# An audio tower of two attention layers: eight slots of probabilities, two slots of query rows, one norm ahead of the experts, the last blocks one by one

## The edit

- `probs` has eight slots instead of six.
- The query rows `qp` hold two parts instead of three; a part's rows are written only once the last scores of the part that used the slot are made.
- The second norm ahead of the experts goes: the variance that it would find is put into the first one's square root (v(1+eps)+eps^2), and the experts' first product reads the same transposed rows as the gate.
- The token stage scans backwards first, then the first 250 tokens forwards, then the rest. The bias comes as one row and is spread over the partitions by a product with ones.
- The last group of heads of the last part works through block 4's keys (five chunks of 125 queries) and then block 5's (six chunks). The denominators are spread by a product with `own_sum`, the sums are divided where they are, and they go straight into the output product, whose weights lie spread over 32-row bands (`wo_heads`, eight more small loads). `turnlast` and `aolast` go.
- In the last two blocks the rounding works on centred rows, not on normed ones, and the inverse deviation is worked out beside it on GpSimd.
- All lists of the order table are new. The end of TensorE's list is shown.

```diff
-RING = 6
+RING = 8
-BY_VECTOR = {(0, 0), (0, 2), (1, 0), (1, 1), (2, 0), (3, 0), (4, 1)}
+BY_VECTOR = {(0, 0), (0, 2), (1, 0), (1, 1), (3, 0), (4, 1)}
+def chunks_of(layer, p, g):
+    if (layer, p, g) == LAST_GROUP:
+        return [(kb, 0, TB) for kb in KEYS[p] if kb <= BP * p] + [(kb, TB, TB) for kb in KEYS[p]]
+    return [(kb, TP - n, n) for kb in KEYS[p] for n in (TB if kb == BP * p + 1 else TP,)]
+def q_slot(layer, p):
+    return (layer * NP + p) % 2
+def last_scores(layer, p):
+    before = divmod(layer * NP + p - 2, NP)
+    return score_steps(*before, NG - 1, len(chunks_of(*before, NG - 1)) - 1)[-1]
...
-        norm(2, p, ("apply", 1, p))
         for half in range(2):
-            add(("w1", p, half), ("xt", 2, p), ("mask", p), ("bias1",), ("b2",), ("picks",))
+            add(("w1", p, half), ("xt", 1, p), ("mask", p), ("bias1",), ("b2",), ("picks",))
...
 # the end of PE's list
-scores:1:2:3:1:0 ffn:0 scores:1:2:3:1:1 values:1:2:3:0
-scores:1:2:3:2:0 scores:1:2:3:3:0 values:1:2:3:1 scores:1:2:3:3:1 wofirst:4 scores:1:2:3:4:0 qt:1
-scores:1:2:3:4:1 values:1:2:3:2 values:1:2:3:3 scores:1:2:3:5:0 scores:1:2:3:5:1 ffn:1 values:1:2:3:4
-values:1:2:3:5 wofirst:5 turnlast:4 turnlast:5 aolast:4 aolast:5 wolast:4 wolast:5 qtlast:4 ffnlast:4 qtlast:5
-ffnlast:5
+scores:1:2:3:1:0 values:1:2:2:5 scores:1:2:3:2:0 scores:1:2:3:3:0 aofirst denfirst scores:1:2:3:4:0
+values:1:2:3:0 values:1:2:3:1 values:1:2:3:2 values:1:2:3:3 values:1:2:3:4 wofirst:4 scores:1:2:3:5:0 denlast:4
+scores:1:2:3:6:0 scores:1:2:3:7:0 wolast:4 scores:1:2:3:8:0 qt:1 scores:1:2:3:9:0 values:1:2:3:5 values:1:2:3:6
+scores:1:2:3:10:0 values:1:2:3:7 values:1:2:3:8 values:1:2:3:9 values:1:2:3:10 wofirst:5 denlast:5 ffn:1
+qtlast:4 wolast:5 ffnlast:4 qtlast:5 ffnlast:5
 # the end of DVE's list
+ffn:0 turn:1:2:0 apply:4:1 quant:1 denfirst wofirst:4 denlast:4 store:0 wolast:4 statslast:4 quantlast:4
+wofirst:5 denlast:5 ffn:1 wolast:5 statslast:5 quantlast:5 ffnlast:4 storelast:4 store:1 ffnlast:5 storelast:5
...
-        qp = sb("qp", [SROWS, NP, H, TP], BF16)
+        qp = sb("qp", [SROWS, 2, H, TP], BF16)
...
             def strips(s, layer, w, p, piece):
                 sp.wait_ge(s_spread[layer][w][p][piece], 16)
+                if w == 0 and layer * NP + p >= 2:
+                    sp.wait_ge(s_scores, SCORES[last_scores(layer, p)] + 1)
...
-            def turnlast(s, t):
-            def aolast(s, t):
+            def denfirst(s):
+                pe.wait_ge(s_osb, 2 * NP * NG - 1)
+                o = take(pe, s)
+                pe.wait_ge(s_own_sum, 2)
+                filled(mm(o[:, 0:TP], own_sum[:], os_[:, 1, :, 0, :], start=True, stop=True), s)
+            def denlast(s, t):
+                pe.wait_ge(s_osb, 2 * NP * NG + t - LAST[0])
+                o = take(pe, s)
+                filled(mm(o[:, 0:TB], own_sum[:], os_[:, 1, t - LAST[0], 1, :], start=True, stop=True), s)
             def wolast(s, t):
-                o = take(pe, s, ("aolast", t))
-                filled(mm(o[0:TB, 0:D], xt[:, 1, t * TB:(t + 1) * TB], w_o1[:, 1], start=True, stop=True), s)
+                o = take(pe, s, ("denfirst",))
+                mm(o[0:TB, 0:D], os_[:, 1, t - LAST[0], 0, :], wo_heads[0], start=True, stop=False)
+                await_done(pe, ("denlast", t))
+                filled(mm(o[0:TB, 0:D], os_[:, 1, t - LAST[0], 1, :], wo_heads[1], start=False, stop=True), s)
...
 # GpSimd: the root
-                plus = g.tensor_scalar(veps[:, at], mv[:, at, 1], EPS, None, ALU.add)
+                if n == 1:
+                    plus = g.tensor_scalar(veps[:, at], mv[:, at, 1], 1.0 + EPS, EPS * EPS, ALU.mult, ALU.add)
+                else:
+                    plus = g.tensor_scalar(veps[:, at], mv[:, at, 1], EPS, None, ALU.add)
...
 # VectorE: the scans
-                v.tensor_tensor_scan(fwd[:, 1:T], factor, xin[:, 1:T], fwd[:, 0:1], ALU.mult, ALU.add).then_inc(s_scan, 1)
-                v.tensor_tensor_scan(bwd[:, 0:T - 1][:, ::-1], factor, xin[:, 0:T - 1][:, ::-1],
+                v.tensor_tensor_scan(bwd[:, 0:T - 1][:, ::-1], decay[:].broadcast_to([128, T - 1]), xin[:, 0:T - 1][:, ::-1],
                                      bwd[:, T - 1:T], ALU.mult, ALU.add).then_inc(s_scan, 1)
+                v.tensor_tensor_scan(fwd[:, 1:TP], decay[:].broadcast_to([128, TP - 1]), xin[:, 1:TP],
+                                     fwd[:, 0:1], ALU.mult, ALU.add).then_inc(s_scan, 1)
+            def scanrest(s):
+                dve.wait_ge(s_scan, 2)
+                v.tensor_tensor_scan(fwd[:, TP:T], decay[:].broadcast_to([128, T - TP]), xin[:, TP:T],
+                                     fwd[:, TP - 1:TP], ALU.mult, ALU.add).then_inc(s_scan, 1)
...
 # VectorE: the last blocks
-            def turnlast(s, t):
-                step(v.reciprocal(rden[:, j], ov[:, :, DH]), t)
-                consumed(v.tensor_tensor(ao[:, t, 128:256]..., ov[:, :, 0:DH], rden[:, j]..., ALU.mult), s)
+            def denlast(s, t):
+                o = await_full(dve, s)
+                inverse, to = sums_inverse[:, j * TB:(j + 1) * TB], os_[:, 1, j, 1, :]
+                v.reciprocal(inverse, o[:, 0:TB]).then_inc(s_den, 1)
+                dve.wait_ge(s_den, j + 2)
+                consumed(v.tensor_tensor(to, to, inverse, ALU.mult), s)
...
-            def applylast(s, t):
-                dve.wait_ge(s_root[t], 2)
-                step(v.tensor_scalar(xn[:, t, :], res[:, t, :], mv[:, t, 0:1], rstd[:, t:t + 1], ALU.subtract, ALU.mult), t)
             def quantlast(s, t):
-                dve.wait_ge(s_tail[t], TAIL_APPLIED)
+                dve.wait_ge(s_tail[t], TAIL_MOMENTS)
+                step(v.tensor_scalar(xn[:, t, :], res[:, t, :], mv[:, t, 0:1], None, ALU.subtract), t)
                 step(v.tensor_reduce(am[:, 0, t:t + 1], xn[:, t, :], AX.X, ALU.max, apply_absolute_value=True), t)
...
```

More of the change, by code:

```diff
@@ L131, in score_steps @@
 def score_steps(layer, p, g, k):
-    return [("scores", layer, p, g, k, half) for half in range(GH * queries_of(p, k) // 500)]
+    return [("scores", layer, p, g, k, half) for half in range(GH * chunks_of(layer, p, g)[k][2] // 500)]
+def q_slot(layer, p):
[3 more added lines that the diff above has]
+    return score_steps(*before, NG - 1, len(chunks_of(*before, NG - 1)) - 1)[-1]
 def shift_of(layer, p, g):
@@ L231, in attention @@
                 a = (layer * NP + p) * NG + g
-                for k, kb in enumerate(KEYS[p]):
+                for k, (kb, _, _) in enumerate(chunks_of(layer, p, g)):
                     for s in score_steps(layer, p, g, k):
@@ L235, in attention @@
                     add(("values", layer, p, g, k), *score_steps(layer, p, g, k), ("v", layer, kb),
-                        *[("sums",) + divmod((a - ABANKS) // NG, NP) + ((a - ABANKS) % NG,)] * (a >= ABANKS and k == 0))
+                        *[("sums",) + divmod((a - ABANKS) // NG, NP) + ((a - ABANKS) % NG,)] * (a >= ABANKS and k == 0),
+                        *[("sumslast", LAST[0])] * ((layer, p, g) == LAST_GROUP and k == last_chunk(LAST[0]) + 1))
+                if (layer, p, g) == LAST_GROUP:
+                    for t in LAST:
+                        add(("sumslast", t), ("values", layer, p, g, last_chunk(t)))
+                    continue
                 add(("sums", layer, p, g), ("values", layer, p, g, len(KEYS[p]) - 1),
@@ L242, in all_steps @@
     add(("scan",))
+    add(("scanrest",), ("scan",))
+    add(("bias0",))
     add(("prepare",))
     for p in range(NP):
-        add(("tok", p), ("scan",))
+        add(("tok", p), ("scan",), *[("scanrest",)] * (p > 0))
         norm(0, p, ("tok", p))
@@ L258, in all_steps @@
         values_of(0, 0)
-    add(("loads",), *[("strips", 0, w, NP - 1, 0) for w in range(2)])
+    add(("loads",), *[("strips", 0, w, NP - 2, 0) for w in range(2)])
     add(("loads2",), ("loads",))
@@ L311 @@
[L311 to L330, removed]
@@ new lines @@
+max:0:2:2 scores:0:0:1:0:1 values:0:0:0:0 values:0:0:0:1 max:0:2:3 max:0:2:4 shiftpe:0:1:0 v:0:4 max:0:2:5
+scores:0:0:1:1:0 max:0:2:6 scores:0:0:2:0:0 max:0:2:7 shiftpe:0:1:1 scores:0:0:2:0:1 max:0:2:8 max:0:2:9
+scores:0:0:2:1:0 max:0:2:10 max:0:2:11 values:0:0:1:0 values:0:0:1:1 max:0:2:12 max:0:2:13 max:0:2:14
+values:0:0:2:0 values:0:0:2:1 max:0:2:15 scores:0:0:3:0:0 scores:0:0:3:0:1 max:0:3:0 max:0:3:1 v:0:5
+shiftpe:0:2:0 turn:0:0:0 max:0:3:2 scores:0:0:3:1:0 max:0:3:3 max:0:3:4 scores:0:1:0:0:0 shiftpe:0:2:1
@@ new lines @@
+values:0:1:1:2 max:0:4:5 shiftpe:0:3:1 ao:0:0 max:0:4:6 scores:0:1:2:0:0 max:0:4:7 scores:0:1:2:0:1
+values:0:1:1:3 max:0:4:8 scores:0:1:2:1:0 max:0:4:9 max:0:4:10 scores:0:1:2:1:1 max:0:4:11 wo:0:0
+scores:0:1:2:2:0 max:0:4:12 scores:0:1:2:3:0 max:0:4:13 wo:0:1 scores:0:1:2:3:1 max:0:4:14 max:0:4:15 max:0:5:0
+scores:0:1:3:0:0 values:0:1:2:0 values:0:1:2:1 values:0:1:2:2 values:0:1:2:3 scores:0:1:3:0:1 max:0:5:1
+scores:0:1:3:1:0 max:0:5:2 turn:0:1:0 max:0:5:3 scores:0:1:3:1:1 scores:0:1:3:2:0 max:0:5:4 max:0:5:5 bias1
@@ new lines @@
```

(43 more changed lines are left out.)

432 lines of the change are left out of this document (227 added, 205 removed).

## What the kernel has to compute

```python
h = tok(x, W, b)                                   # moving averages both ways in time, then a product with W, plus b
h = h + attn0(layernorm(h), Wqvk, Wo)              # causal, 16 heads of 16, scores / 16
h = h + experts(layernorm(h), Wg, s, b, W1, b1, W2, b2)
h = h + attn1(layernorm(h), Wqkv, Wo)              # rotary, causal, scores / 4
h = h + int8_product(layernorm(h), rhs)            # both operands rounded to int8 by their largest element
# x is (8, 128, 750): T = 750 tokens, D = 256 columns

def experts(x, ...):                               # 8 experts of 64 hidden columns; the best one alone counts
    top1 = argmax(x @ Wg.T)
    xhat = (x - mean(x)) * rsqrt(var(x) + 1e-5)    # a second norm, of what is a norm already
    y = sum over e of (top1 == e) * (gelu((xhat * s[e] + b[e]) @ W1[e] + b1[e]) @ W2[e] + b2[e])

def int8_product(lhs, rhs):
    lhs_scale = max(absmax(lhs, rows), 1e-12) / 127
    q_lhs = clip(round(lhs / lhs_scale), -127, 127)
    return (q_lhs @ q_rhs) * lhs_scale * rhs_scale
```

## Baseline

| | |
|---|---|
| median of 3 executions | 273.11 us (272.99 to 274.84) |
| the profiled execution | 274.06 us, span 272.3 us on the slowest core |
| spans of the cores | 268.6 to 272.3 us |
| TensorE busy | 251.1 us (92%), 2318 matmuls |
| VectorE busy | 223.7 us (82%) |
| ScalarE busy | 196.9 us (72%) |
| GpSimd busy | 64.3 us (24%) |

### Profiler output for the unedited kernel

The page is one execution under the profiler, slowest core; times in us unless marked ns, Lnnn a source line. Parts: engine busy times, 40 slices in busy tenths (PEclk is TensorE's granted clock), DMA queues, the critical chain, the costliest instruction groups (busy, mean ns, idle before and its releaser), DMA issues.

```text
span 272.3 us, 6261 instructions; the slowest of 8 cores (268.6 to 272.3 us)
## 1 busy us (share of the span) xinstructions
PE 251.1 (92%) x2318; PEld 181.3 (67%) x2318; DVE 223.7 (82%) x655; ACT 196.9 (72%) x332; POOL 64.3 (24%) x129
## 2 busy tenths in 40 slices
PE   8969999997999999999998999899999999999932
PEld 4628996665777767678566689757676666676511
DVE  5768989995989999863488868789989998998774
ACT  8877658784777768896677574958686888878701
POOL 6163003220113413112053400322111230112020
PEclk9999999997999999999999999999999999999975
DMA  6400583489400000000000016500470000000111
GB/s 104 126 0 2 158 183 100 94 165 273 177 4 2 0 2 0 4 1 2 0 2 0 0 45 171 127 1 0 122 204 20 4 0 2 2 0 2 40 40 38
DMA packets 10627, 15.10 MB, mean 55 GB/s; under 512 B 1270, under 2 KB 8420, under 8 KB 10596
## 3 DMA queue, kind: packets, MB, share of 16 engines
q1 hardware_dynamic: 10596, 14.69, 21.3%
HBM read 10.84 MB, written 3.84 MB: 54 GB/s over the span
## 4 chain that ended last, share of the span: by engine, by line
PE 61%; DVE 21%; DMA 6%; issue 3%; ACT 3%; SPq 3%; POOL 2%; DVEq 0%; ACTq 0%
PE acc L914 12%; PE st L894 12%; PE bank L874 10%; DVE bank L1480 4%; PE bank L800 4%; PE bank L973 4%; PE bank L962 4%; SPq L764 2%; DMA kp<-spread 2%; DVE columns L1483 2%; PE bank L829 2%; PE bank L981 2%; PE bank L790 2%; PE bank L925 2%; DMA spread<-parts 2%
## 5 line engine op out<-in xcount | busy, mean ns | idle before, releaser
L1169 ACT ACTIVATE probs<-st 125x500 f32<-125x500 f32 x168 | 93.2, 588 | 26.2 <-PE st L894 24.2
L1480 DVE CUSTOM_DVE_ANT_0 bank<-bank,causal 125x500 f32<-125x500 f32 (+1 forms) x128 | 76.7, 627 | 3.6 <-PE bank L874 3.4
L874 PE MATMUL bank<-kp,qp 96*125 96x250 bf16 (+1 forms) x384 | 69.9, 266 | 4.6 <-DMA kp<-spread 2.0
L894 PE MATMUL st<-qp,kp 108*125 108x250 bf16 (+1 forms) x384 | 62.3, 264 | 0.4 <-ACT probs L1169 0.4
L874 PEld LDWEIGHTS bank<-kp,qp 96*125 96x125 bf16 x384 | 44.0, 136 | 23.6 <-issue 10.9
L1338 POOL TENSOR_SCALAR_AFFINE_SELECT probs<-probs 125x500 f32<-125x500 f32 x48 | 30.7, 643 | 116.9 <-ACT probs L1169 116.8
L914 PE MATMUL acc<-probs,va 125*17 125x250 f32 (+1 forms) x768 | 48.5, 354 | 0.0
L894 PEld LDWEIGHTS st<-qp,kp 108*125 108x125 bf16 x384 | 40.0, 138 | 10.8 <-ACT probs L1169 6.1
L1125 ACT ACTIVATE qp<-bank 12x1000 bf16<-12x1000 bf16 (+1 forms) x32 | 31.8, 998 | 15.0 <-PE bank L1099 12.2
L1483 DVE TENSOR_REDUCE mx<-bank 125x1 f32<-125x250 f32 x64 | 26.6, 415 | 3.9 <-PE bank L874 3.2
L914 PEld LDWEIGHTS acc<-probs,va 125*17 125x17 f32 x768 | 15.8, 96 | 13.9 <-issue 5.9
(11 more groups left out here) (186 smaller groups left out, 401.9 us busy)
## 6 DMA issues: line engine op xcount, KB each, us to landing
spread<-parts SPq DMA_DIRECT2D x8, 375.0 KB, 3.7
qp<-spread SPq DMA_DIRECT2D x24, 125.0 KB, 3.3
kp<-spread SPq DMA_DIRECT2D x24, 125.0 KB, 3.5
w<-in_w SPq DMA_DIRECT2D x2, 512.0 KB, 9.2
w_qvk<-in_wqvk SPq DMA_DIRECT2D x1, 768.0 KB, 8.4
w_qkv<-in_wqkv SPq DMA_DIRECT2D x1, 768.0 KB, 11.5
w_o<-in_wo SPq DMA_DIRECT2D x2, 256.0 KB, 9.4
misc<-in_misc SPq DMA_DIRECT2D x1, 506.0 KB, 7.5
```

The lines of the kernel that those rows point to most:

```text
L874: last = mm(o[0:TB, j * n + k:j * n + k + w], qp[0:KROWS, p, h0 + j, i % BP * TB:(i % BP + 1) * TB], kp[layer][0:KROWS, (k0 + k) // TP, h0 ...
L894: last = mm(st[n % SBANKS][0:TB, j * nq:(j + 1) * nq], kp[layer][:, kb // BP, h, kb % BP * TB:(kb % BP + 1) * TB], qp[:, p, h, TP - nq:TP] ...
L1169: nc.scalar.activation(probs[:, chunk % RING, half * 500:(half + 1) * 500], st[n % SBANKS][0:TB, 0:500], ACT.Exp, scale=scale).then_inc(s_ ...
L1480: ins = v.tensor_tensor_reduce(o[0:TB, 0:n], o[0:TB, 0:n], causal[:, SPLIT * TB - n:SPLIT * TB], 1.0, NEG, ALU.add, ALU.max, to)
```

## Forecast, written ahead of the run

The prediction took TensorE to bound the kernel up to 258 us and a VectorE chain after it; 2.5 us (end), 3 us (middle) and 1 us (start) made 6.5 us off 273.1: 266.6 us, between 262.5 and 271.5.

## On the chip

The kernel now needs 3.1% less time.

| | before | after |
|---|---|---|
| median | 273.5 us (272.99 to 274.84, 4 executions) | 265.5 us (265.26 to 265.7, 4 executions) |
| ratio after / before | | 0.9689, interval 0.9649 to 0.9729 |
| span, slowest core of the profiled execution | 272.3 us | 263.7 us |
| spans, mean of the 8 cores over the executions | 270.2 us | 262.8 us |
| TensorE busy, slowest core | 251.1 us | 244.9 us |

The change makes the kernel 8.0 us faster.

The account below looks back on a forecast made before the run.

Parts of the forecast that it names:

- TensorE sets the time up to the last 14 us: Whole kernel: TensorE busy nearly throughout up to 258 us; behind 258.6 us a serial chain on VectorE sets the end.
- Eight slots: Middle of the kernel: eight slots let exponentials run ahead, worth about 0.5 us of small waits.
- The norm: Middle: without the second norm, 1.3 us less TensorE work, and 1.5 us more where the last part's experts' chain holds TensorE.
- The start: Token stage: only a third of the second scan, 1.68 us before, stands ahead of the first product; about 1 us less.
- The end: Last group of heads and blocks 4 and 5: shorter chain on VectorE against more products; net 2.5 us less.
- The new way of dividing: End: a copy, short product, one division and product replace two transpositions, two divisions and a product; about 1 us less.
- The root off the chain and one rounding instead of two: End: inverse root on GpSimd leaves the chain, some 0.9 us; block 5 no longer waits behind block 4's rounding, 2.3 us.
- The narrower chunks: End: last group takes 44 products of scores and 44 of values in place of 24 each; roughly 1.5 us more.
- The strongest way to the other side: Loads wait for query slots, searches wait 2 to 3 us per layer, block 4's chain delays block 5: 275.5 us.
- the middle: Attention and experts between start and end: the norm's removal and the eight slots, together 3 us less.

## Looking back

### Why the prediction was right in time and wrong in its parts

266.6 us was forecast, between 262.5 and 271.5, and 265.5 us was measured. The direction, the range and the near size are right. The sum is not the one that happened: its largest real term was missing, and two of its terms gave nothing or less. That the time came out within 1.1 us is in good part luck, as these misses cancel.

**The main cause.** The new order of TensorE's list gathers the products of probabilities with values into 35 runs instead of 64; a run is a stretch of them with no other product between. These products have 17 output rows and stand at four column positions of the array, four at work at once. A run costs some 0.26 us beyond its work: eight products alone take 0.55 us, eight inside a long run 0.42 us, the product ahead of a run is held up for about 0.09 us and the one behind it for about 0.05 us. Added up over start times, as the mean of the eight cores, value products and what they hold up take 46.0 us for 55.2 us, 9.2 us less. Of these, 0.9 us also came with the slots and the loads' order alone, which leave the 64 runs. The profile's own rows say it directly: 808 products in 42.6 us where 768 with the same columns took 48.0 us (48.5 us on the slowest core, with a stretch at half clock). With the same products split again into 74 runs they took 50.2 us, or 56.1 us with what they hold up, and the mean span rose by 11 us, of which 10.1 us are these. The Trainium skill, "TensorEngine Tiling (Array Packing)", section "Key Properties", says that changing the tiling mode, not just the tile, drains TensorE; by that rule a run pays at both its ends, and the trace agrees, as both neighbours are held up, and a change between bf16 and f32 products of full width costs nothing.

What was not shown is the way forward. With the values gathered in the old order the kernel was slower, 282.2 us with six slots and 283.5 us with eight: the products' time, with what they hold up, fell by about 7 us, and waits between TensorE, VectorE and ScalarE grew by more. So the gain from fewer runs rests on the two traces and on the splitting, and was had only with all engines' lists rewritten together.

The account of the span from the two traces, 270.5 to 262.8 us as the mean of the eight cores:

| | us | what another kernel shows |
|---|---|---|
| value products, each from its start to the next start | -5.2 | slots alone: -0.9; split again: +4.8 |
| what they hold up ahead and behind | -3.9 | split again: +5.3 |
| TensorE's other work up to the last of them | +1.1 | the norm taken out alone: -1.3; the old end put back: about -2 |
| TensorE's waits and the start, up to there | +1.5 | not traced |
| from there to the end of VectorE's work | -3.0 | the old end put back: +3.0 |
| from there to the end of the span | +1.8 | the middle part's store moved ahead: -1.8 |
| sum | -7.7 | measured -7.7 |

Point by point:

- *TensorE sets the time up to the last 14 us.* Right: it is busy for 93% of the span, and its busy time fell by 5.1 us as the mean of the cores (6.2 us on the slowest), most of the gain.
- *Eight slots, 0.5 us of small waits.* This is where the missing term belongs. The slots and the loads' order alone gave 0.9 us in the mean span (ratio 0.9926); the two were not parted. The gain that the new order brought is not in waits but in the value products and their neighbours. A busy row was read as fixed work; it held 64 runs, and their cost. The mean of 354 ns of one product in the page could not show that, since overlapping products hide it; start to next start in the timeline does.
- *The norm, 1.3 us of TensorE work and 1.5 us through the chain of the last part's experts.* The first half held: taken out alone it took 1.3 us off TensorE's work, 0.9 us off the kernel's time (ratio 0.9967) and 1.4 us off the mean span. The second did not come: TensorE's idle time between the layers fell only from 1.6 to 1.1 us.
- *The start, 1 us, since only a third of the second scan stands ahead of the first product.* Nothing came. On the slowest core the part of the scan that is needed now ends at 7.29 us, but TensorE's 14 warm-up products run until about 7.2 us and a bias product follows, so the first token product starts at 7.64 us and the first result is added at 9.57 us; before it was 9.28 us. As the mean of the cores it is 9.2 us for 9.3 us. Only VectorE's row was read, and not what held TensorE at that time.
- *The end, 2.5 us net.* It costs 1.4 us instead: with the old end put back the mean span was 261.4 us for 262.8 us (two executions). The end is the attention's last group of heads and the rounding and int8 product of blocks 4 and 5, the last two blocks of tokens. Three steps of it can be judged apart. The new way of dividing, about 1 us: it held, as block 5's last add now starts 3.2 us behind the last product with values instead of 4.1 us, though the reciprocals of the spread sums, 128 x 250 and 128 x 125 elements, take 1.71 and 0.93 us where the small ones took 0.2 us. The root off the chain and one rounding instead of two, 3.2 us: from that add to the end of VectorE's work it is 6.1 us for 8.2 us, so 2.1 us. The narrower chunks, 1.5 us of more products: the columns are the same, and eight value products of 125 columns take 0.21 us where eight of 250 take 0.42 us, so the products themselves cost almost nothing (TensorE is busy for 244.5 us, with the old end for 243.9 us, as means of the cores); but block 4's sums and output products now stand ahead of block 5's values, and the last product with values comes 2.5 us later than with the old end. What was not looked at: the order puts a store of 250 tokens 1 us ahead of the last one, and from the end of VectorE's work to the end of the span it became 4.3 us for 2.4 us. With that store moved ahead the last wait was 2.4 us again, 0.6 us was paid in the chain, and the mean span fell by 1.1 us.
- *The strongest way to the other side, waits of 2 to 3 us for the query slots, 275.5 us.* It did not come: the loads waited 0.2 us in all for the last scores. On the contrary, with the keys' strips loaded ahead of the queries' the search of layer 0's last part, which had waited up to 1.77 us for them, waits on no core.
- *The adding up.* The terms as written give 2.7 us for the end and 3.3 us for the middle, and 7.0 us in all; they were rounded down to 2.5, 3 and 6.5 us.

The half clock in the kernel before, seen on two of eight cores, on one of them behind the 1.77 us wait, seemed to be a cause and is nearly none: with the searches moved behind the wait, the slowest cores gained and the others lost as much, and the time was 0.9977 of the one before, interval 0.9935 to 1.0019.

### What to carry to other kernels

When small products work at tile positions beside full-width ones, count the runs and not only the products: measure start to next start for a short and a long run, and for the products ahead and behind, and the difference is what each run costs. Gather them together with the lists of the engines that feed and empty them; gathered on TensorE's list alone they cost this kernel 9 to 11 us. For an earlier start look at what the next engine is doing at that moment. At the end look at what a shorter last chain puts ahead of the work it waits for, and beyond the last instruction of the chain to what is queued ahead of the last store.

### What the runs showed of the hardware

- Products at four column positions run four at a time: eight f32 products of 250 columns take 0.42 us inside a run, where one full-width f32 product of 250 columns takes 0.21 us. The Trainium skill, "TensorE: Matmul & The Clock Gate", section "The mechanism", says that products at different tile positions overlap in the array; the trace agrees.
- A run of them between full-width products costs about 0.26 us: 0.09 us in the product ahead, 0.13 us within, 0.05 us in the product behind. It shows up as busy time, not as idle time: with 39 more runs TensorE's busy time rose by 9.6 us and its idle time by 1.3 us. Between bf16 and f32 products of full width there is no such cost (0.110 us for a score product ahead of either).
- VectorE's reciprocal is dear by the element: 128 x 250 f32 elements take 1.71 us and an element-wise product of the same size 0.42 us; 128 x 125 take 0.93 and 0.29 us. A reciprocal of 125 x 1 takes 0.17 us.
- A store of 250 rows issued 1 us ahead of the last one came with a wait of 3.1 us for the stores at the end; with it moved ahead the wait was 1.2 us.
